# A fused attention, S5 and MLP kernel: outputs in token order, skip term on GpSimd, zero test from ScalarE sums, new call orders

### What does this kernel compute?

```python
# layer 0, per batch (v = x, q = condition vector)
row_zero = v.sum(-1) == 0
self_feat = concat([v, where(row_zero, 0, q)]) @ W_self.T + b_self
output = self_feat
for d in range(2):                       # 20 keys, 16 heads, label mask and bias
    w = softmax(where(mask, q_d . k_d / 4, NEG) + label_bias)
    output = output + (w @ self_feat[:, :20]) @ Wout[d] + bout[d]
y = v + relu(output)
# layer 1
mod = t @ Wm + bm                        # shift_a, scale_a, gate_a, shift_ff, scale_ff, gate_ff
u = ln(y) * (1 + scale_a) + shift_a
a_y = 2 * Re(scan(u @ B_bar) @ C) + D_diag * u
y = y + gate_a * a_y
m = (ln(y) * (1 + scale_c) + shift_c) * (1 + scale_ff) + shift_ff
return y + gate_ff * (gelu(m @ W1 + b1) @ W2 + b2)
```

### What does the change do?

The last products of the S5 and MLP stages swap their operands, so that the data are the weights and the output comes in token order. The gates then vary along the free axis: they are turned into rows once (`gate_columns`, `gate_turns`, `gate_rows_out`), stored to DRAM and loaded per batch, broadcast to all partitions (`load_gates`). S5's gate is multiplied into the output weights (`gated_weights`); the skip term is built from the layer norm on GpSimd (`skip_term`, `skip_sum`); `y2` is kept by GpSimd with the gated bias added (`keep_y2`). The token sums for the zero test come from ScalarE copies with an accumulator (`token_sums`), VectorE compares, and four small DMAs lay the columns into a row (`nonzero_row`). The last result and its store go by halves. The xT load of batch 2 stands ahead of w1. The rest is the order of calls.

```diff
 # SyncE
             def load_x(u):
-                waited(sp, y_ready, u)
-                sp.dma_start(x[:], dram["x"][bass.ds(u, 1)].rearrange("b (t p) f -> p (b t) f", p=P)).then_inc(s_x, 16)
+                waited(sp, y_ready, u - 1)
+                sp.dma_start(x[:, u % 2], dram["x"][u].rearrange("(t p) f -> p t f", p=P)).then_inc(s_x[u % 2], 16)
+            def nonzero_row(u):
+                sp.wait_ge(nz_slots, 1)
+                sp.wait_ge(nzc_ready, u + 1)
+                for row in (u, 32 + u):
+                    for t in range(NT):
+                        sp.dma_start(f32(nz[row:row + 1, u, t * P:(t + 1) * P]), nzc[:, u % 2, t:t + 1])\
+                            .then_inc(nz_ready[u % 2], 16)
+            def load_gates(u):
+                if u == 0:
+                    sp.wait_ge(gates_stored, 16)
+                if u >= 3:
+                    sp.wait_ge(kept_s, u - 2)
+                    sp.wait_ge(ffg_ready, NT * (u - 2))
+                sp.dma_start(grow[:, u % 3].rearrange("p j f -> p (j f)"),
+                             dram["gates"][u:u + 1].broadcast_to([P, NJ * F])).then_inc(grow_loaded[u % 3], 16)
+            def store_half(t):
+                sp.wait_ge(res_ready, GIVEN + B + t)
+                sp.dma_start(dram["out"][B - 1, t * P:(t + 1) * P], res[:, t]).then_inc(s_out, 16)
...
             value_rows(0)
+            load_xT(2)
             sp.wait_ge(kh_ready, D)
             sp.wait_ge(low["wq"], 1)
             load("w1")
+            copies_of_values(1)
+            value_rows(1)
+            nonzero_row(1)
+            load_adj(2)
...
             load("w2")
-            copies_of_values(1)
-            load_xT(2)
-            value_rows(1)
-            load_adj(2)
-            load_x(1)
+            load_gates(0)
+            load_gates(1)
+            load_gates(2)
+            load_x(2)
...
                 value_rows(i + 3)
                 load_adj(i + 4)
-                load_x(i + 3)
+                nonzero_row(i + 3)
+                load_x(i + 4)
                 store(i)
+                load_gates(i + 3)
 # GpSimd (take_gate is gone)
+            def gated_weights(u):
+                waited(pool, c_ready, u)
+                pool.wait_ge(grow_loaded[u % 3], 16 * (u // 3 + 1))
+                if u == 0:
+                    pool.wait_ge(cw_ready, 1)
+                pool.tensor_tensor(cwg[:], cw[:], grow[:, u % 3, 0], ALU.mult).then_inc(cwg_ready, 1)
+            def keep_y2(u):
+                pool.wait_ge(y2_ready, u + 1)
+                pool.wait_ge(res_ready, GIVEN + u)
+                pool.wait_ge(grow_loaded[u % 3], 16 * (u // 3 + 1))
+                pool.tensor_tensor(y2_kept[:], y2[:], grow[:, u % 3, 2].unsqueeze(1).broadcast_to([P, NT, F]),
+                                   ALU.add).then_inc(kept_s, 1)
             def skip_term(u):
-                pool.wait_ge(u_ready, KT * u + KT)
-                pool.tensor_tensor(gdu[:], uT[:], cur_a[:, 6:6 + KT].unsqueeze(2).broadcast_to([P, KT, N]), ALU.mult)\
-                    .then_inc(gdu_ready, 1)
+                for t in range(NT):
+                    pool.wait_ge(ln_s[0], NT * u + t + 1)
+                waited(pool, y2_ready, u)
+                pool.wait_ge(mod_ready, 1)
+                pool.wait_ge(grow_loaded[u % 3], 16 * (u // 3 + 1))
+                row = lambda j: grow[:, u % 3, j].unsqueeze(1).broadcast_to([P, NT, F])
+                pool.tensor_tensor(skip[:], ln[:, 0], row(3), ALU.mult).then_inc(skip_step, 1)
+                pool.wait_ge(skip_step, 2 * u + 1)
+                pool.tensor_tensor(skip[:], skip[:], row(4), ALU.add).then_inc(skip_step, 1)
+            def skip_sum(u):
+                pool.wait_ge(skip_step, 2 * u + 2)
+                pool.wait_ge(y_ready, u + 1)
+                pool.tensor_tensor(skip[:], skip[:], y[:], ALU.add).then_inc(skip_ready, 1)
 # ScalarE (mlp_output and keep_y2 are gone)
+            def token_sums(u):
+                act.wait_ge(s_x[u % 2], 16 * (u // 2 + 1))
+                waited(act, nzc_ready, u - 1)
+                waited(act, x_summed, NT * u)
+                for t in range(NT):
+                    act.activation(summed_x[:, t], x[:, u % 2, t], ACT.Copy, accum_out=xsum[:, u % 2, t:t + 1])\
+                        .then_inc(x_summed, 1)
+            def gate_rows_out():
+                act.wait_ge(cols_turned, 1)
+                act.activation(gate_rows[0:B * NJ * KT], ps[0:B * NJ * KT, PROB, KT * P:KT * P + P], ACT.Copy)\
+                    .then_inc(gates_copied, 1)
+                act.wait_ge(gates_copied, 1)
+                act.dma_start(dram["gates"].rearrange("b (r p) -> (b r) p", p=P), gate_rows[0:B * NJ * KT])\
+                    .then_inc(gates_stored, 16)
 # TensorE (rowsums, s5_transposes and mlp_transposes are gone)
+            def gate_turns():
+                pe.wait_ge(cols_ready, 1)
+                pe.wait_ge(bwt_copied, 1)
+                pe.transpose(ps[0:B * NJ * KT, PROB, KT * P:KT * P + P],
+                             gate_cols[:].rearrange("p b j k -> p (b j k)"), ident).then_inc(cols_turned, 1)
             def s5_out(u):
...
-                for f in range(KT):
-                    last = pe.matmul(bank(B6, KT, N)[:, f], cw[:, f * P:(f + 1) * P], cz, start=True, stop=True)
+                for t in range(NT):
+                    last = pe.matmul(bank(B6, NT, F)[:, t], cz[:, t * P:(t + 1) * P], cwg[:], start=True, stop=True)
             def mlp_down(u, q, ua):
...
-                        last = three(ps[:, SCORE + f, 0:N], w2_h[:, k, cols], w2_l[:, k, cols], gl_h[:, k],
-                                     gl_l[:, k], k == 0, k == FT - 1)
+                        last = three(ps[:, SCORE + t, 0:F], gl_h[:, k, rows_t], gl_l[:, k, rows_t], w2_h[:, k],
+                                     w2_l[:, k], k == 0, k == FT - 1)
             def turn(un, ua, ub, uc):
-                rowsums(ua)
                 mlp_up(uc, 0)
                 features(ua)
                 condition_part(ua)
                 mlp_up(uc, 1)
+                additive(ua)
                 ln_transposes(ub, 0)
                 queries(ua, 0)
                 s5_in(ub)
                 queries(ua, 1)
-                additive(ua)
                 mlp_up(uc, 2)
                 scores(ua, 0)
                 scores(ua, 1)
                 mlp_up(uc, 3)
-                s5_out(ub)
                 mlp_down(uc, 0, ua)
                 mlp_down(uc, 1, ua)
-                s5_transposes(ub)
+                s5_out(ub)
+                own_features(ua)
                 prob_transposes(ua, 0)
                 mlp_down(uc, 2, ua)
                 prob_transposes(ua, 1)
                 mlp_down(uc, 3, ua)
-                own_features(ua)
                 ln_transposes(ub, 1)
-                mlp_transposes(uc)
                 attend(ua, 0)
                 attend(ua, 1)
 # VectorE (gated is gone)
             def nonzero(u):
-                dve.wait_ge(row_sums, u + 1)
-                dve.tensor_scalar(nz[0:64], ps[0:64, sums_bank(u), 0:N], 0.0, const[0:64, bass.ds(u + C_BSEL, 1)],
-                                  ALU.not_equal, ALU.mult).then_inc(nz_ready, 1)
+                dve.wait_ge(x_summed, NT * (u + 1))
+                if u >= 2:
+                    dve.wait_ge(nz_ready[u % 2], 32 * NT * (u // 2))
+                dve.tensor_scalar(nzc[:, u % 2], xsum[:, u % 2], 0.0, None, ALU.not_equal).then_inc(nzc_ready, 1)
             def s5_residual(u):
-                dve.wait_ge(at_ready, u + 1)
-                waited(dve, y2_copied, u)
-                dve.tensor_tensor(y2[:], bank(B6, NT, F), y[:], ALU.add).then_inc(y2_ready, 1)
+                dve.wait_ge(c_ready, u + 1)
+                dve.wait_ge(skip_ready, u + 1)
+                waited(dve, kept_s, u)
+                dve.tensor_tensor(y2[:], bank(B6, NT, F), skip[:], ALU.add).then_inc(y2_ready, 1)
+            def gate_output(u):
+                dve.wait_ge(kept_s, u + 1)
+                for t in range(NT):
+                    dve.wait_ge(ff_ready, NT * u + t + 1)
+                    dve.tensor_tensor(ffg[:, t], ps[:, SCORE + t, 0:F], grow[:, u % 3, 1], ALU.mult)\
+                        .then_inc(ffg_ready, 1)
             def result(u):
-                dve.wait_ge(fft_ready, u + 1)
                 dve.wait_ge(s_out, 16 * (GIVEN + u))
-                dve.tensor_tensor(res[:], bank(B7, NT, F), y2_kept[:], ALU.add).then_inc(res_ready, 1)
+                dve.wait_ge(ffg_ready, NT * (u + 1))
+                dve.tensor_tensor(res[:], ffg[:], y2_kept[:], ALU.add).then_inc(res_ready, 1)
...
                 normalize(ub, 1)
+                gate_output(uc)
+                result(uc)
                 mlp_low(ub)
-                result(uc)
                 residual(ua)
```

More of the change, by code:

```diff
@@ L59 @@
 SIN_SCALE = 6.2831845
+NJ = 5
 C_ID = 0
@@ L69 @@
 C_LATE = C_HEAD + HB
-C_TIME = C_LATE
+C_VMASK = C_LATE
+C_KEPT = C_VMASK + CHUNK_AT[NC]
+C_TIME = C_KEPT
 C_REP = C_TIME + N
```

(221 more changed lines are left out.)

301 lines of the change are left out of this document (147 added, 154 removed).

### What did one profiled run look like?

How to read it: one execution, slowest core, us unless ns; L and a number is a source line. 1 busy time by engine, 2 the same in 40 slices (tenths; PEclk the granted TensorE clock), 3 DMA queues, 4 the chain that set the end, 5 groups by cost and what they waited for, 6 DMA issues and landing times.

```text
span 265.2 us, 5136 instructions
## 1 busy us (share of the span) xinstructions
PE 242.2 (91%) x1854; PEld 228.4 (86%) x1854; DVE 201.6 (76%) x430; ACT 169.1 (64%) x314; POOL 106.0 (40%) x178
## 2 busy tenths in 40 slices
PE   2879989577899999999999999999999999898894
PEld 1668888556699999999999999999999999798793
DVE  0688958897879968996899679967996799667331
ACT  1256537451597668776877687768777757573571
POOL 5776480566313740464046414641464404311000
PEclk9999999959999999999999999999999999999999
DMA  7988295323422032222422142213300200010101
GB/s 208 402 296 313 43 315 157 104 50 83 117 51 67 20 103 68 64 58 67 110 43 72 58 117 44 71 44 121 86 1 8 75 0 1 2 40 2 41 2 40
DMA packets 21979, 23.65 MB, mean 89 GB/s; under 512 B 12657, under 2 KB 17266, under 8 KB 21570
## 3 DMA queue, kind: packets, MB, share of 16 engines
q1 hardware_dynamic: 20992, 22.34, 28.4%
q10 hardware_dynamic: 962, 0.98, 1.4%
HBM read 18.30 MB, written 4.72 MB: 87 GB/s over the span
## 4 chain that ended last, share of the span: by engine, by line
PE 65%; DVE 11%; ACT 7%; DMA 5%; SPq 5%; POOL 4%; issue 3%; ACTq 0%; DVEq 0%
PE ps L924 12%; PE ps L925 12%; PE ps L926 12%; PE ps L1050 6%; PE ps L1008 5%; DMA xT<-in_xT 3%; PE ps L1021 3%; PE ps L1063 3%; SPq L365 2%; PE ps L1072 2%; PE ps L1080 2%; DMA const<-in_const 2%; PE ps L1128 2%; PE ps L1006 1%; PE ps L941 1%
## 5 line engine op out<-in xcount | busy, mean ns | idle before, releaser
L924 PE MATMUL ps<-gl_h,w_h 128*128 128x256 f32 x128 | 38.5, 300 | 0.7 <-DVE gl_l L1475 0.7
L924 PE MATMUL ps<-m_h,w_h 128*128 128x256 f32 x128 | 37.0, 289 | 0.0
L741 ACT ACTIVATE late<-ps,small 128x256 f32<-128x256 f32 x64 | 26.9, 473 | 14.9 <-PE ps L926 14.9
L926 PE MATMUL ps<-gl_h,w_l 128*128 128x256 f32 x128 | 36.2, 283 | 0.0
L925 PE MATMUL ps<-gl_l,w_h 128*128 128x256 f32 x128 | 36.1, 282 | 0.0
L926 PE MATMUL ps<-m_h,w_l 128*128 128x256 f32 x128 | 35.7, 279 | 0.0
L925 PE MATMUL ps<-m_l,w_h 128*128 128x256 f32 x128 | 35.7, 279 | 0.0
L503 POOL TENSOR_TENSOR soft<-soft,srec 128x640 f32<-128x640 f32 x16 | 21.7, 1356 | 18.9 <-DVE srec L1404 18.9
L1475 DVE TENSOR_TENSOR gl_l<-late,gl_h 128x512 fp32r<-128x512 f32 x32 | 22.5, 706 | 6.2 <-ACT gl_h L744 6.1
L924 PEld LDWEIGHTS ps<-gl_h,w_h 128*128 128x128 f32 x128 | 24.4, 190 | 1.9 <-issue 1.1
L925 PEld LDWEIGHTS ps<-gl_l,w_h 128*128 128x128 f32 x128 | 24.4, 191 | 0.1
(11 more groups left out here) (206 smaller groups left out, 712.8 us busy)
## 6 DMA issues: line engine op xcount, KB each, us to landing
adj<-in_adj SPq DMA_DIRECT2D x8, 440.0 KB, 3.6
vo<-label_values SPq DMA_DIRECT2D x8, 320.0 KB
xT<-in_xT SPq DMA_DIRECT2D x8, 256.0 KB, 2.8
late<-in_wmod SPq DMA_DIRECT2D x1, 2048.0 KB, 9.2
x<-in_x SPq DMA_DIRECT2D x8, 256.0 KB, 3.6
stage<-in_w SPq DMA_DIRECT2D x2, 1024.0 KB, 6.3
out<-res SPq DMA_DIRECT2D x8, 256.0 KB, 3.3
vo_rows<-vo SPq DMA_DIRECT2D x32, 56.0 KB, 2.0
```

What stands on the lines that cost most here:

```text
L741: act.activation(gl[:, k], bank((PROB, B7)[q % 2], 2, N)[:, k % 2], ACT.Gelu_apprx_tanh, bias=b12[:, k:k + 1]).then_inc(gelu_s, 1)
L924: pe.matmul(out, wh, xh, start=first, stop=False, skip_group_check=True)
L926: return pe.matmul(out, wl, xh, start=False, stop=last, skip_group_check=True)
```

### How long did it take before?

| | |
|---|---|
| time, median of 3 (lowest to highest) | 267.61 us (267.44 to 268.66) |
| the profiled execution: own time, span | 267.07 us, 265.2 us |
| TensorE matmul busy | 242.2 us, 91%, 1854 instructions |
| VectorE busy | 201.6 us, 76%, 430 instructions |
| ScalarE busy | 169.1 us, 64%, 314 instructions |
| GpSimd busy | 106.0 us, 40%, 178 instructions |
| mean granted TensorE clock | 0.987 of full |
| chain that ended last, by engine | PE 65%, DVE 11%, ACT 7%, DMA 5%, SPq 5%, POOL 4%, issue 3% |
| DMA | 21979 packets, 23.65 MB |

### Faster or slower?

The kernel now needs 0.86% more time.

| | before | changed |
|---|---|---|
| time, median | 268.66 us (267.44 to 269.44) | 270.37 us (269.4 to 274.74) |
| ratio of times, 95% interval | | 1.0086 (1.0044 to 1.0128) |
| profiled execution: own time, span | 267.07, 265.2 us | 271.55, 269.7 us |

What follows compares the result with a forecast made beforehand. TensorE was taken as the limit in the middle, busy 28.00 of 28 us. From 267.6 us, minus 7.5 (middle), 4 (start) and 3 (end), plus 2 (gaps), gave 255.1; predicted 255.8 us, range 250.5 to 262.5.

Steps and rivals of the forecast that it cites:

- TensorE is the limit in the middle, and what leaves it shortens the turns: Middle turns: TensorE busy 28.00 of 28 us, so 12 matmuls fewer per batch save some 7.5 us where it is full.
- a gap ahead of the next MLP: Each of five turns: ScalarE activations and a VectorE subtraction outlast the covering attention matmuls, some 0.4 us each, 2 us given back.
- 4 us back at the start: Start: xT load of batch 2 moved ahead of w1 ends an 8.55 us wait; 4 us back, these batches' removed work included.
- less what it costs: Start: unpriced deduction within the 4 us, for the gate rows' trip through DRAM and the zero test's small transfers.
- opposite case: Every turn: the zero test's row arrives late behind the adj load; 2 us per turn and a late start, 270 us; slower 0.05.
- 3 us back at the end: End: ScalarE's 0.57 us, transposes, half the store's time, and in the S5 tail two gated sums go; 3 us saved.
- GpSimd has room: Middle: GpSimd is busy only 11.84 of 28 us, so what the change adds to it has room.

### Why was the prediction wrong?

**TensorE is the limit in the middle, and what leaves it shortens the turns: right in direction, half in size.** The forecast took 1.38 us per batch off TensorE, 0.48 for four row sums and 0.90 for eight transposes, and gave 0.4 us per turn back for a gap ahead of the next MLP. A turn went from 26.68 to 26.14 us, 0.54 and not 0.98. Row sums and gap came together as forecast: with the row sums put back on TensorE, and all the rest of the change kept, a turn took 26.20 us, so the four were worth 0.06 us net where the forecast had 0.08. The gap came, some 0.5 us a turn (2.4 us in five waits for the low part of the MLP's input), and the row sums had filled it. The term of the sum that was mis-sized is the transposes: that same kernel lacks only them in TensorE's turns, and its turn was 0.48 us shorter than before, not 0.90. In the kernel before the eight took 0.86 us where they stood, so the matmuls that are left took some 0.4 us a turn longer, with TensorE never idle; which of the new orders does this, no run shows.

**4 us back at the start: wrong, and this is the step that cost the sign.** The forecast saw one wait of 8.55 us, for the xT load of batch 2 behind two large weights, and priced the zero test's new way with "less what it costs". The wait did go, but in the profiled executions the first attention result came at 55.22 us instead of 46.39. The main cause of the slowdown is the new way of the zero test, whose cost the forecast named and left out of its sum: ScalarE sums of a loaded x, a compare, and four small transfers per batch in the one queue of SyncE. The row of flags of batch 0 stood behind a 2 MB load and landed 8.0 us after its issue, and TensorE waited 2.27 us for it. With batch 0's test on TensorE the row of batch 1 was the next to be late: it stood behind the 1 MB load of w1 and a store that waited 7.3 us. With both back on TensorE it was the sums of batch 2, which waited for an x load behind w2. With the whole zero test put back on TensorE and all the rest of the change kept, the kernel took 267.7 us, a ratio to before of 0.996 (0.992 to 1.000) instead of 1.009 (1.004 to 1.013): 1.2%, 3.3 us. With batch 0's test alone put back nothing was gained (ratio 1.0087), as the row of batch 1 took over; with those of batches 0 and 1 the ratio was 0.9996. That the new way as a whole is the cause is shown by these times; that it acts through the places in the queue, and not through the ScalarE sums themselves, is read from the traces. The forecast's own opposite case had named the rows' place in the queue, but in every turn: in the turns they land about 2 us after issue and TensorE waited for them only 0.6 us in all. That its 270 us is close to the measured time is luck. The DMA queue part of this is also a rule of the Trainium skill (DMA: Bandwidth & Descriptors, "Queues, rings and completion order"): on each DMA engine the pieces of one issuer's queue are consumed in order. The trace agrees: issued ahead of the 2 MB load the row landed after 2.0 us. By itself this moved the time hardly at all (ratio 1.0072).

Nor was the named wait worth 4 us by itself. With only that load moved in the kernel before, it took 270.2 us, a ratio of 1.0079. In the trace TensorE idled later instead, for other producers; why the time rose above that of the kernel before is not settled. A wait on the chain is a price only if nothing stands close behind it.

**3 us back at the end: wrong in sum.** From the start of the last MLP matmul to the last VectorE end it is 1.38 us instead of 2.10, and from there to the end of the span 2.1 instead of 2.6, so 1.2 us came as forecast. What stands ahead gave it all back: from the residual of batch 6 to the end of the span it is 61.8 us instead of 61.7. GpSimd's new operations, which the forecast called free since GpSimd has room, ran into the scans of batches 6 and 7, which took 1.80 and 1.67 us instead of 0.69. With two GpSimd operations held behind these scans the ratio was 0.9997 instead of 1.0086, some 2.4 us, of which the trace explains 1.2, nearly all by the scan of batch 6: second cause, shown by time and by trace. This is what the Trainium skill states (SBUF — State Buffer, "SBUF: two separate sides"): a GpSimd operation that reads SBUF and a VectorE operation with two SBUF inputs exclude each other for a whole instruction. The trace agrees: the 1.28 us GpSimd operation started 0.02 us before the scan of batch 6, and the scan's 1.80 us ended 0.54 us behind it, against 0.69 us for a scan alone. Even with both scans short the stretch to the end of the span took 60.6 us, 1.1 us less than before and not 3; what holds the rest is not shown.

**What stays open.** With the zero test back the first attention result was still 2.6 us later than before, and the condition part of batch 0 ran at 22.96 us instead of 15.15. The new call orders (keys, values and modulations ahead of the first features) and the gate rows' trip through DRAM were not tried by themselves. Nor was it tried whether the two gains found, 3.3 us and the scans' 1 to 2 us, add up. All marks within a kernel are from one execution each, and those at the start vary by up to 3 us between executions.

### What carries over to other kernels?

A result that is made on an engine in half a microsecond and now travels by small transfers costs its place in the issuer's queue: at the start, among the weight loads, ask for each transfer what stands ahead of it, and for each batch by itself. Room on GpSimd is not free room as long as VectorE's long chains, here the scan, run at the same time. And price removed TensorE work by what the turn loses, not by the pieces' own time: 0.86 us of transposes gave 0.48, and row sums that filled a gap gave 0.06.

### What did the runs show of the hardware?

- A transfer of 128 values from a column to a row (4-byte pieces) took 2.0 us to land with nothing ahead of it in its queue, 8.0 us behind a 2 MB load, and mostly 0.54 to 0.60 us of SyncE to issue (at most 1.12).
- TensorE's clock was granted at half (1.2 of 2.4 GHz) after stretches with waits: in the changed kernel it was busy 2.31 us of 24 to 28 us, and from 28 to 36 us the clock was 0.50. With one load moved earlier in the kernel before, TensorE was busy 1.74 and 2.03 of 4 us in 48 to 56 us instead of 3.26 and 1.87, and 56 to 72 us ran at a mean of 0.65 instead of 0.86.
- A VectorE scan of 0.69 us took 1.67 to 1.80 us when a GpSimd operation on a 128x512 tile ran at its start; with two such operations held back both scans took 0.69 us again.
